# Last LSTM: input and bias products in halves, one or two per step in every step, and the unread product of each step taken out

### Which function is being tuned?

```python
def step(carry, xs):
    h, c = carry
    xi_t, xf_t, xg_t, xo_t = xs            # xt @ U_i + b_i, ...
    i_t = jax.nn.sigmoid(xi_t + h @ V_i)
    f_t = jax.nn.sigmoid(xf_t + h @ V_f)   # not used
    g_t = jnp.tanh(xg_t + h @ V_c)
    o_t = jax.nn.sigmoid(xo_t + h @ V_o)
    c_new = h * c + i_t * g_t
    h_new = o_t * jnp.tanh(c_new)
    return ((h_new, c_new), h_new)
(_, _), hs = lax.scan(step, (h0, c0), (xi, xf, xg, xo))   # 128 steps
x = x + swapaxes(hs, 0, 1)
```

### Which lines change?

Input and bias products cover half of the columns (256) each, 12 pieces in place of 6 products. Place 0, 2, 4, 6 of a half issues two pieces, place 1, 3, 5, 7 one. The 384-column product of each step is gone. The six products ahead of the first step become the same 12 pieces.

```diff
-                def inputs(t, half, k, part):
-                    w = slice(k * N, (k + 1) * N)
+                HW = GW // 2
+                def inputs(t, half, k, part, side):
+                    w, to = slice(k * N, (k + 1) * N), gates[half][:, k, side * HW:(side + 1) * HW]
                     if part == 0:
-                        T.matmul(gates[half][:, k, :], U3[:, w],
-                                 XN[:, bass.ds(t, AHEAD), :].rearrange("d a b -> d (a b)"),
-                                 start=True, stop=False, skip_group_check=True)
+                        T.matmul(to, U3[:, w],
+                                 XN[:, bass.ds(t + side * (AHEAD // 2), AHEAD // 2), :].rearrange("d a b -> d (a b)"),
+                                 start=side == 0, stop=False, skip_group_check=True)
                     else:
-                        T.matmul(gates[half][:, k, :], b3[:, w], ones_row[:], start=False, stop=False,
-                                 skip_group_check=True)
+                        T.matmul(to, b3[:, w], ones_row[:, 0:HW], start=False, stop=False, skip_group_check=True)
+                PIECES = [(k, part, side) for k in range(3) for side in range(2) for part in range(2)]
+                def pieces_of(place):
+                    first = place // 2 * 3 + place % 2 * 2
+                    return PIECES[first:first + 2 - place % 2]
...
-                for k in range(3):
-                    inputs(0, 0, k, 0)
-                    inputs(0, 0, k, 1)
+                for k, part, side in PIECES:
+                    inputs(0, 0, k, part, side)
...
-                        if place < 6:
-                            inputs(i * STEPS + (half + 1) * AHEAD, 1 - half, place // 2, place % 2)
-                        T.matmul(rows[(j // 2 + 1) % 2][:, N:4 * N], ident,
-                                 XN[:, 0:6, :].rearrange("d a b -> d (a b)"),
-                                 start=True, stop=True, skip_group_check=True)
+                        for k, part, side in pieces_of(place):
+                            inputs(i * STEPS + (half + 1) * AHEAD, 1 - half, k, part, side)
```

### What did one profiled run look like?

One profiled execution on the slowest core, in us unless ns is written; L12 is line 12 of the kernel. 1 busy time (PEld: TensorE's weight loads), 2 busy tenths in 40 slices (PEclk: granted clock), 3 DMA queues, 4 the chain that ended last, 5 costly groups with the idle time before them and its releaser, 6 DMA issues. The chain is left out here.

```text
span 2028.6 us, 28228 instructions
## 1 busy us (share of the span) xinstructions
PE 1764.9 (87%) x7005; PEld 1116.3 (55%) x7005; DVE 1323.0 (65%) x5422; ACT 930.3 (46%) x2523; POOL 318.0 (16%) x732
## 2 busy tenths in 40 slices
PE   4999999995675688899966999999999768999998
PEld 3777677773222244322354777777776554555554
DVE  3666665557888879787486888884155584444443
ACT  2673555542642343333211666666666632333332
POOL 1222222220000000000010333333333010100000
PEclk6555776665987899899966999999999876999999
DMA  5000000000000000000000000000000000000000
GB/s 171 1 1 1 1 1 1 1 1 0 0 0 0 0 1 0 0 0 1 10 32 0 1 0 0 0 0 0 0 1 1 1 1 0 11 11 21 10 10 21
DMA packets 14558, 16.04 MB, mean 8 GB/s; under 512 B 1780, under 2 KB 11768, under 8 KB 13816
## 3 DMA queue, kind: packets, MB, share of 16 engines
q1 hardware_dynamic: 14456, 14.95, 2.7%
HBM read 10.75 MB, written 4.19 MB: 7 GB/s over the span
## 5 line engine op out<-in xcount | busy, mean ns | idle before, releaser
L1320 PE MATMUL psum<-wide,Wih 128*128 128x512 f32 (+1 forms) x504 | 323.4, 759 | 119.8 <-DVE win_o L1374 61.5
L1593 PEld LDWEIGHTS psum<-Whh,hT 128*128 128x128 f32 x2048 | 248.3, 192 | 61.7 <-issue 55.4
L1593 PE MATMUL psum<-Whh,hT 128*128 128x128 f32 x2048 | 249.3, 275 | 0.0
L1576 PE MATMUL psum<-wide,Wih 128*128 (+1 forms) x516 | 242.7, 593 | 1.1 <-PEq L1500 1.1
L1320 PEld LDWEIGHTS psum<-wide,Wih 128*128 128x128 f32 x504 | 103.3, 209 | 249.2 <-issue 100.6
L1624 ACT ACTIVATE scaled<-psum,weight 128x128 f32<-128x128 f32 x512 | 145.9, 369 | 125.4 <-PE psum L1593 125.4
L1645 POOL TENSOR_TENSOR total<-total,scaled 128x512 f32<-128x512 f32 x112 | 142.7, 1274 | 245.2 <-ACT scaled L1624 245.2
L233 PE MATMUL psum<-tab 128*128 128x256 f32 x312 | 170.7, 649 | 0.0
L1610 ACT ACTIVATE hT<-psum,b 128x512 f32<-128x512 f32 x258 | 167.5, 695 | 6.9 <-PE psum L1576 5.8
L1323 PE MATMUL psum<-win_o,Whh 128*128 128x512 f32 (+1 forms) x288 | 137.5, 560 | 0.0
L1772 PEld LDWEIGHTS psum<-lstm_state,lstm_V 128*128 128x128 f32 x768 | 99.4, 196 | 68.6 <-DVE lstm_state L1844 55.4
(11 more groups left out here) (545 smaller groups left out, 3234.7 us busy)
## 6 DMA issues: line engine op xcount, KB each, us to landing
out<-x SPq DMA_DIRECT2D x16, 256.0 KB, 3.4
tab<-in_tables SPq DMA_DIRECT2D x1, 1378.5 KB, 6.0
Wih<-in_Wih SPq DMA_DIRECT2D x1, 1024.0 KB, 5.5
Whh<-in_Whh SPq DMA_DIRECT2D x1, 1024.0 KB, 7.6
Wih<-in_W SPq DMA_DIRECT2D x1, 1024.0 KB, 6.1
Whh<-in_W SPq DMA_DIRECT2D x1, 1024.0 KB, 8.1
L_gnn_Wg<-in_L_gnn_Wg SPq DMA_DIRECT2D x2, 64.0 KB, 5.2
L_gnn_W<-in_L_gnn_W SPq DMA_DIRECT2D x2, 64.0 KB, 3.2
```

What stands on the lines that cost most here:

```text
L1320: mm = T.matmul(bank[4 * j + gate][:, 0:cols], wih[:, w], at(p, batches, count, i * 2 + j, s), start=True, stop=s == 0)
L1576: T.matmul(bank[2 * (n % 2) + c][:, :], prm["W1"][:, e * HIDDEN + c * N:e * HIDDEN + (c + 1) * N], xnT[:, bass.ds(g, 1), :].rearrange("p a ...
L1593: mm = T.matmul(bank[4 + e % 2][:, at], hT[e % 2][c][:, at], prm["W2"][:, w:w + DIM], start=c == 0, stop=c == 1)
```

### How fast was the old version?

| | us |
|---|---|
| time, median of 3 (lowest to highest) | 2025.95 (2018.52 to 2028.94) |
| the profiled execution's time | 2030.38 |
| its span | 2028.6 |
| TensorE busy in the span | 1764.9 (87%) |
| VectorE / ScalarE busy | 1323.0 / 930.3 |
| mean granted TensorE clock of the span | 0.839 |

### What did the forecast say?

The last LSTM's 128 dependent steps set the end: at low clock 363 us, TensorE limiting even places and the chain odd ones, against 318.5, so 45 slower, 2071 us; some full-clock stretches make it 2062, range 2022 to 2078.

### Did it help?

Run time went up by 3.8%.

| | before | after |
|---|---|---|
| time, median (lowest to highest), us | 2026.33 (2018.52 to 2028.94) | 2103.39 (2101.53 to 2105.39) |
| span of the profiled execution, us | 2028.6 | 2103.6 |
| from the first recurrent product to the end, us | 2028.6 - 1704.05 = 324.5 | 2103.6 - 1698.23 = 405.4 |
| granted TensorE clock, whole span | 0.839 | 0.758 |

The ratio is 1.0382, 95% interval 1.0361 to 1.0404: 77 us slower. The last LSTM alone is 81 us longer; it began 6 us earlier in this profile. The work that the change doesn't touch ended 7.6 us earlier (first input product at 1684.43 against 1692.03), and the 12 pieces ahead of the loop take 13.80 us where six products took 12.02.

The account below looks back on a forecast made before the run.

Parts of the forecast that it names:

- The unread products are off the end's path in part, and without them a step would take 2.23 us at full clock.: Last LSTM's loop at 2.4 GHz: with filler out and TensorE never late, eight steps take 17.84 us, against 19.13 before.
- The clock goes down because steps with little beside the recurrent products were followed by drops, and input products mixed with one-row bias products already ran at 0.50 ahead of the loop.: Last LSTM's loop: every place becomes as thin as places 6 and 7, so the clock is low for most of it.
- Some stretches would still be granted the full clock, so 2062 us rather than 2071.: Last LSTM's loop: low clock throughout gives 2071 us, 45 slower; some full-clock stretches make 2062 the likeliest time.
- The step at low clock: 3.15 us where two pieces are issued, 2.53 where one is, 2.84 in the mean.: Loop steps: even places 1.33 + 2 x 0.91 on TensorE, odd ones 2.23 + 0.30 on the chain; 128 steps take 363 us.
- The rival, that the clock stays up and the time ends near 2000 us,: Loop without filler: sixteen halves save 20.6 us, first steps about 5 more: 2000 us; faster by over 0.5% given 0.17.

### Why was the prediction right about the direction and too small in the size?

The main cause of the 77 us is TensorE's clock. Over 260 us of the last LSTM the granted clock was 0.98 (close to 2.4 GHz throughout) before the change and 0.50 (1.2 GHz) after it, and the step went from 2.39 to 3.12 us. With the unread 128-row product put back and the halves kept, the clock was 1.00 and the time 2020.5 us beside 2030.4 for the kernel before.

- *The unread products are off the end's path in part, and without them a step would take 2.23 us at full clock.* Right as a sum: in the kernel with its bias products over 128 rows, seven steps in a row at full clock took 15.86 us, 2.27 each. The changed kernel never ran at that clock.
- *The clock goes down because steps with little beside the recurrent products were followed by drops, and input products mixed with one-row bias products already ran at 0.50 ahead of the loop.* Right, and the second reason carried more than the first. The unread product put back into every step of the changed kernel over one row left the clock at 0.50 and the time at 2299.9 us; over 128 rows, 1.00 and 2020.5. With the bias products widened to 128 rows and nothing unread, the clock was 0.89 and the time 2006.8 us. The Trainium skill (TensorE: Matmul & The Clock Gate, "What's actually happening") says that the gate is set by how busy the engine has recently been. The traces agree with that rule only if busy isn't read as the profile's busy share: the changed kernel was 100% busy at 0.50, the one with 128-row biases 78% busy at 0.89.
- *Some stretches would still be granted the full clock, so 2062 us rather than 2071.* Wrong. Every 10 us of the loop stood at 0.50. Mixed clocks do come, but from the order of the work. With the unread product taken out of the kernel before and its products left whole, the clock was 0.64 and the time 2068.5 us, and a step at 0.50 took 3.14 us, as in the changed kernel. With the halves reordered, inputs ahead of biases, clock and time were 0.62 and 2066.2 us, and an estimated half of the gain in the loop was the clock. In the even spread no stretch reaches the full clock, and that is the other half of the loss: 38 us for the unread product alone, 77 for both together.
- *The step at low clock: 3.15 us where two pieces are issued, 2.53 where one is, 2.84 in the mean.* This is the term that was mis-sized. Measured: 3.42 and 3.64, 2.68 and 2.72, mean 3.12. Half a product was priced at half of the 1.82 us of a whole one, 0.91, but that whole one stood between products of 128 rows. In the changed kernel one-row pieces stand between 128-row products, and the sum had no price for the changes between them. In an unbroken alternation ahead of the loop, whole products took 2.00 us and halves 1.15: 0.85 for 256 columns, and 0.30 that halving doesn't touch. With the bias products over 128 rows, steps at the same low clock took 3.15 and 2.53 us, just what was predicted. A one-row piece behind the recurrent products lengthened them too, to 1.47 us where 1.33 was counted. In the steps with one piece TensorE had up to 1.31 + 1.15 + 0.26 = 2.72 us of work, so one of the two kinds was set by it and not by the chain. The missing 0.28 us a step makes 128 x 0.28 = 36 us: 2071 + 36 = 2107, against 2103.4 measured.
- *The rival, that the clock stays up and the time ends near 2000 us,* fell by the clock alone. With the unread product in the first 16 steps only, the clock came up to 1.00 within 8 us, was 0.50 again from 8 us behind the last of them to the end, and the time was 2103.3 us, so it wasn't a matter of how the loop is entered.

What stays open: the split of the gain of the 128-row biases (some 36 us fewer changes between one row and 128, some 60 us clock) is an estimate from a few steps, and that kernel's 23.6 us under the one before rest on one execution of each. How rows enter into the grant inside the chip, and what in a change from one row to 128 takes the time, no run shows.

### What carries over to other kernels?

Before taking out work that nobody reads, look at the granted clock where it stands: if thin stretches are followed by 0.50, the work may be paying for the rest. Read what keeps the clock as products over all 128 rows, not as the busy share: a bias product over one row fills TensorE's time and earned nothing here. Made over 128 rows with zeros it brought the clock to 0.89 with no extra product, and the shortest time of all. Where one-row products must stay, put them next to one another. Price a piece from a row of the same clock, the same size and the same neighbours.

### What did the runs show of the hardware?

- Products over one row don't hold the clock. With whole input and bias products in turn TensorE, 100% busy, stayed at 0.50 for the 12 us ahead of the loop in the kernel before. With the biases over 128 rows the clock came up 4.4 us after the first such product. The 127 added rows of weights were zeros, so large values in them are not what it takes.

```profile
1692.00:1704.00 12.00, 11.97 (x12) 0.50 0.00 0
```

- The clock can fall with no idle time at all: behind six 128-row pieces and a run of six one-row pieces it went from 1.00 to 0.50, TensorE 100% busy throughout.
- A product over one row isn't cheaper than one over 128, and next to its like it isn't dearer: six one-row pieces of 256 columns in a row took 2.78 us at full clock, 0.46 each, against 0.43 for a piece over 128 rows among others of 128. The Trainium skill (TensorE: Matmul & The Clock Gate, "Why this matters for your kernels") has a single product over 32 rows take the time of one over 128; these one-row pieces agree.
- What costs is the change. With one-row and 128-row pieces in turn, each of either kind took 1.15 us at 1.2 GHz, against 0.85 without changes.
